# Reordering the end of a latent attention on eight cores: two groups of transposes moved ahead of value products, and one normalisation moved ahead of an addition

## The chip, the cores and the metric

The kernel runs on the 8 cores of one Trainium2 chip, one program for all of them. Cores 0 to 3 are one die, 4 to 7 the other. Each core writes its own 256 rows of the output, and no core waits for another. The metric is the device time of the slowest core in microseconds (us); a time given for a kernel is the median of several runs.

## The reference

Four residual blocks on x of shape (2, 1024, 256), each fed by a layer norm:

```python
x = x + attn_a(layernorm(x))      # linear attention, 16 heads of 16
x = x + ffn(layernorm(x))         # ternary weights, inner size 704
x = x + attn_b(layernorm(x))      # latent causal attention, 16 heads
x = x + ffn(layernorm(x))         # the same weights again
```

The change lies at the end of the third block and at the start of the fourth. In the third, for each head, the scores are masked, `probs = softmax(scores)`, `out = probs @ v`, and the outputs of the 16 heads side by side are multiplied by a projection. The fourth normalises the 256 columns of each row (mean, variance, then `(x - mean) / sqrt(var + eps)`) and runs gate, up and down products.

## The kernel before

Each core holds 1024 rows of one batch as keys and values (8 tiles of 128 rows) and computes the outputs of two query tiles of its own, called tile 0 and tile 1 below (`OWN`, two of the eight). Products are kept near 32-bit accuracy by splitting operands into a high and a low part, so a probability tile has a `p_hi` and a `p_lo`, an output tile an `ot_hi` and an `ot_lo`. Engines run without a common order: every engine has its own instruction stream, written out by hand, and waits on semaphores that others count up. An engine executes its stream in order, so an instruction that waits holds up everything behind it on that engine.

The loop over the heads (PE: L1731 to L1740, VectorE: L1429 to L1436, ScalarE: L1567 to L1579). For head h, query tile 1 sees all 8 key tiles and query tile 0 the first 4. PE makes the scores (`scores(h, 1)`, `scores(h, 0)`), VectorE the masked minima, ScalarE the exponentials (`exps`), and the probabilities must then be turned so that keys lie on partitions. For heads 0 to 14 the 8 blocks of tile 1 are turned by DMA (issued by SP, L1245: `hi_turned`, `lo_turned`), and the 4 blocks of tile 0 by PE (`turn_probs(h, 0)`, group 2). `values(h, 1)` and `values(h, 0)` (L1679) then multiply the turned probabilities by v, three heads later, in 36 matmuls in all. Both write one PSUM bank, `o_b`, which is the same for every head; `keep_output(h)` on VectorE (L1391) multiplies it by the inverse row sums into `o` and counts `o_kept`. So `values(h)` waits until `o_kept` is h, that is until the output of the head before has left the bank:

```python
if h >= 1:
    pe.wait_ge(o_kept, h)
```

For the last head, 15, there is no DMA: PE turns all three groups (`turn_probs(LAST, 1)`: groups 0 and 1, 8 transposes; `turn_probs(LAST, 0)`: group 2, 4 transposes; L1675), ScalarE copies each group to `p_hi` (L1534) and VectorE forms each `p_lo` (`probs_lo(LAST, g)`, L1379). ScalarE copies group 0 only after its exponentials of tile 0 of head 15.

The end of the heads on PE (L1741 to L1779), in this order: values of head 13; the turns of head 15 (L1743, L1744); values of head 14; the transposes of the kept outputs of heads 0 to 13 (7 blocks for each of 2 tiles, L1764), which wait for `o_kept` to be 14; values of head 15; then the output projection (`project_out`, L1754) with the late transposes of heads 14 and 15 (L1773) in between, which counts `y_done` once for each query tile.

The same on VectorE (L1437 to L1457): `keep_output(13)`; the three `probs_lo(LAST, g)`; for n = 0, 1 `keep_output(14 + n)` and `ot_lo` of tile n (L1443); `ot_lo` of the late block (L1446). Then for each own tile: the addition of the projected output to the residual (L1450, it waits for `y_done` and counts `x_added`), the statistics (L151, L158). Behind both tiles come the two normalisations (L174), each waiting for the inverse deviation that GpSimd (POOL, L165 and L167) computes from the statistics.

The start of the last block (`OwnFfn`). PE runs 14 filler transposes (L59), waits for `x_added` of both tiles, transposes tile 0 (`turn_in(0)`, L1086), runs 5 fillers, transposes tile 1; ScalarE copies each to `f_xt_hi` (L1071), VectorE forms `f_xt_lo` (L1046). The gate and up products (L1096) run over both tiles at once, so the first of them waits for both copies.

Of the kernel before, what the change touches and what calls it, by code (L numbers as in the profile page):

```python
# [28 lines left out]
OWN = (0, HALF)  # L29
# [9 lines left out]
H, NOPE, ROPE, DV = 16, 128, 64, 128  # L39
# [102 lines left out]
def statistics(L, dve, norm, tiles, first_slot, count):  # L142

    for n, t in enumerate(tiles):
        tile_statistics(L, norm, t, first_slot + n)
    aggregate(L, dve, norm, range(first_slot, first_slot + len(tiles)), count)
# [23 lines left out]
def normalise(L, dve, norm, tiles, first_slot, rounds):  # L170

    dve.wait_ge(norm.rstd, rounds)
    for s, t in enumerate(tiles, first_slot):
        L.nc.vector.tensor_scalar(L.xn[:, s, :], L.tile(t), L.mv[:, s, 0:1], L.rstd[:, s:s + 1],  # L174
                                  ALU.subtract, ALU.mult).then_inc(norm.out, 1)
# [958 lines left out]
def latent_attention_and_ffn(L):  # L1134
    nc = L.nc
    with ExitStack() as ctx:
# [36 lines left out]
        norm = Norm(sem)  # L1173
# [46 lines left out]
        LAST = H - 1  # L1220
# [97 lines left out]
        def _(dve):  # L1318
# [57 lines left out]
            def probs_lo(h, g):  # L1376
                blocks = slice(g * PER, (g + 1) * PER)
                dve.wait_ge(p_hi_done, counted(h, g))
                nc.vector.tensor_tensor(p_lo[:, h % PT, blocks, :], pt_b[g].rearrange("p (k n) -> p k n", n=P),  # L1379
                                        p_hi[:, h % PT, blocks, :], ALU.subtract).then_inc(p_lo_done, 1)  # L1380
# [10 lines left out]
            def keep_output(h):  # L1391
                dve.wait_ge(pv_done, NOWN * (h + 1))
                dve.wait_ge(r_sum_done, h + 1)
                nc.vector.tensor_tensor(o[:, :, h * RKV:(h + 1) * RKV],  # L1394
                                        o_b[:, 0:NOWN * RKV].rearrange("p (t n) -> p t n", t=NOWN),
                                        r_sum[:, h % PT, :].unsqueeze(2).to_broadcast([P, NOWN, RKV]), ALU.mult
                                        ).then_inc(o_kept, 1)
# [31 lines left out]
            for h in range(1, H):  # L1429
# [4 lines left out]
                    keep_output(h - 3)  # L1434
                masked_half(h, 0)
                probs_lo(h - 1, GROUPS - 1)  # L1436
            keep_output(H - 3)  # L1437
            for g in on_pe(LAST):
                probs_lo(LAST, g)
            for n in range(NOWN):  # L1440
                keep_output(H - NOWN + n)
                dve.wait_ge(ot_hi_done, n + 1)
                nc.vector.tensor_tensor(ot_lo[:, n, 0:KO - 1, :], turned_early(n), ot_hi[:, n, 0:KO - 1, :], ALU.subtract  # L1443
                                        ).then_inc(ot_lo_done, 1)
            dve.wait_ge(ot_hi_done, NOWN + 1)
            nc.vector.tensor_tensor(ot_lo[:, :, KO - 1, :], turned_late, ot_hi[:, :, KO - 1, :], ALU.subtract  # L1446
                                    ).then_inc(ot_lo_done, 1)
            for n, t in enumerate(OWN):
                dve.wait_ge(y_done, n + 1)
                nc.vector.tensor_tensor(L.tile(t), L.tile(t), y_b[n][:, 0:D], ALU.add).then_inc(x_added, 1)  # L1450
                dve.wait_ge(x_added, n + 1)
                statistics(L, dve, norm, [t], n, HALF + n + 1)
            normalise(L, dve, norm, OWN[0:1], 0, 3)
            normalise(L, dve, norm, OWN[1:], 1, 4)
            own_ffn.input_lo(dve, 0)
            own_ffn.input_lo(dve, 1)
# [135 lines left out]
        def _(pe):  # L1592
# [34 lines left out]
            def query(h):  # L1627


                pe.wait_ge(mh_done, h + 1)  # L1630
                if h == 0:
                    pe.wait_ge(nq_lo_done, 2 * NOWN)
                elif h < EARLY:
                    pe.wait_ge(early_q_lo_done, h)
                elif h > EARLY:
                    pe.wait_ge(q_copied, h - EARLY)
                hi, lo = mh_hi[:, h % 2, :], mh_lo[:, h % 2, :]
                full, rest = slice(0, P), slice(P, MW)
                terms = ((hi[:, full], nq_hi[:, 0, :]), (lo[:, full], nq_hi[:, 0, :]), (hi[:, full], nq_lo[:, :]),
                         (hi[:, rest], nq_hi[:, 1, :]), (lo[:, rest], nq_hi[:, 1, :]))  # L1640
                dst = early_q_b if h < EARLY else q_b
                for n, (m, nq) in enumerate(terms):
                    mm = nc.tensor.matmul(dst[:, 0:QN], m, nq, start=(n == 0), stop=(n == len(terms) - 1))
                mm.then_inc(q_done, 1)

            def scores(h, i, halves=range(NOWN)):

                if h < EARLY:
                    pe.wait_ge(early_q_lo_done, h + 1)
                else:  # L1650
                    pe.wait_ge(q_lo_done, h - EARLY + 1)
                if h >= 1 and i == 0:
                    pe.wait_ge(exp_done[0], h)
                elif h >= 2:
                    pe.wait_ge(rows_lo_done, h - 1)
                own = slice(i * P, (i + 1) * P)
                terms = ((q_hi, k_hi), (q_hi, k_lo), (q_lo, k_hi))
                for a in (a for a in halves if a <= i):
                    for n, (q, keys) in enumerate(terms):
                        mm = nc.tensor.matmul(s_b[i][h % 2][:, a, :], q[:, h % 2, own], keys[:, a * CH:(a + 1) * CH],  # L1660
                                              start=(n == 0), stop=(n == len(terms) - 1))
                    mm.then_inc(s_done[i], 1)

            def turn_probs(h, i):
                pe.wait_ge(exp_done[i], h + 1)
                for g in groups_of[i]:
                    if i == 1:
                        pe.wait_ge(rows_lo_done, LAST)
                    elif h >= 1:
                        pe.wait_ge(p_lo_done, h)  # L1670
                    else:
                        pe.wait_ge(early_q_lo_done, EARLY)
                    for n in range(PER):
                        k = g * PER + n
                        mm = nc.tensor.transpose(pt_b[g][:, n * P:(n + 1) * P], probs[:, h % 2, k * P:(k + 1) * P],  # L1675
                                                 L.ident[:, :])
                    mm.then_inc(pt_done, 1)

            def values(h, i):  # L1679
                if h >= 1:  # L1680
                    pe.wait_ge(o_kept, h)
                else:
                    pe.wait_ge(absorbed.c_lo_done, absorbed.NG)
                dst = o_b[:, i * RKV:(i + 1) * RKV]
                last = len(groups_of[i]) * PER - 1
                if i == 1 and h < LAST:
                    pe.wait_ge(hi_turned[h % 2], turns(h))
                    pe.wait_ge(lo_turned[h % 2], turns(h))
                for k in range(last + 1):
                    if k % PER == 0 and (i == 0 or h == LAST):  # L1690
                        pe.wait_ge(p_lo_done, counted(h, groups_of[i][k // PER]))

                    for n, (pr, v) in enumerate(((p_hi, 0), (p_hi, RKV), (p_lo, 0))):
                        mm = nc.tensor.matmul(dst, pr[:, h % PT, first_block[i] + k, :], v16[:, k, v:v + RKV],  # L1694
                                              start=(k == 0 and n == 0), stop=(k == last and n == 2))
                mm.then_inc(pv_done, 1)
# [34 lines left out]
            for h in range(H):  # L1731
                if h >= 1:
                    scores(h, 1)
                    if h >= 3:
                        values(h - 3, 1)
                        values(h - 3, 0)
                    turn_probs(h - 1, 0)
                    scores(h, 0)
                if h + 2 < H:
                    query(h + 2)  # L1740
            values(H - 3, 1)  # L1741
            values(H - 3, 0)
            turn_probs(LAST, 1)  # L1743
            turn_probs(LAST, 0)  # L1744
            values(H - 2, 1)
            values(H - 2, 0)

            def project_out(t, parts, blocks):
                for part in parts:
# [12 lines left out]
            for t in range(NOWN):  # L1762
# [1 line left out]
                    mm = nc.tensor.transpose(L.pair[1 + t][:, k // PER, k % PER * P:(k % PER + 1) * P],  # L1764
                                             o[:, t, k * P:(k + 1) * P], L.ident[:, :])
                mm.then_inc(ot_done, 1)
            values(H - 1, 1)
            values(H - 1, 0)
            project_out(0, range(2), early)
            pe.wait_ge(o_kept, H)  # L1770
            for t in range(NOWN):
# [67 lines left out]
```

## Time and profile before

| quantity | us |
|---|---|
| median of 3 runs (227.23 to 227.75) | 227.71 |
| the profiled execution's own time | 227.97 |
| span of its slowest cores (6 and 7) | 226.2 |
| span of its fastest core (0) | 225.0 |
| PE busy in the span of core 6 | 210.1 |
| VectorE busy in the span of core 6 | 156.7 |

The time of an execution is its slowest core's span and some 1.8 us around it. PE is busy 93% of the span, but busy means here that a matmul is in flight; what an edit is worth is read from the stretch in which it lies, from 193 us to 211 us of the span.

### The profile page before, as it was taken

What the parts mean: (1) busy time and instruction counts of PE and PEld (TensorE: products, weight loads), DVE (VectorE), ACT (ScalarE), POOL (GpSimd) and SP (SyncE); (2) the same over time, 40 slices, a digit from 0 to 9 for tenths busy, and PEclk for the clock granted to TensorE, in tenths of its full rate; (3) what the DMA queues carried; (4) which work ended last, traced back from release to release, by engine and by line L of the source; (5) the groups of instructions that cost most, each with busy time, mean ns of one, the idle gap of its engine ahead of it and who ended that gap; (6) DMA issues with size and microseconds to landing.
All of it is one profiled execution on the core that took longest, in us unless ns stands there. A gap on an engine that the chain in (4) does not pass through costs nothing.

```text
span 226.2 us, 4888 instructions; the slowest of 8 cores (225.0 to 226.2 us)
## 1 busy us (share of the span) xinstructions
PE 210.1 (93%) x1787; PEld 180.8 (80%) x1787; DVE 156.7 (69%) x393; ACT 128.6 (57%) x270; POOL 91.9 (41%) x157
## 2 busy tenths in 40 slices
PE   6769999888999999999999988999999999799994
PEld 6559988686888988887788666888888987699893
DVE  3655321896578365667879679999999999674453
ACT  2532766635534333344375379899899898643351
POOL 4417399443020000900465636775766745102000
PEclk9997999999999999999999999999999999999998
DMA  6979695001993000000000014959969799500001
GB/s 140 271 205 198 122 212 122 2 4 32 313 269 131 0 0 3 0 1 0 4 0 0 3 44 100 135 120 148 91 149 143 83 145 141 116 4 0 3 0 46
DMA packets 54776, 19.80 MB, mean 88 GB/s; under 512 B 44384, under 2 KB 54752, under 8 KB 54752
## 3 DMA queue, kind: packets, MB, share of 16 engines
q1 hardware_dynamic: 54752, 19.49, 44.6%
q8 instruction: 14, 0.23, 0.5%
q14 instruction: 10, 0.08, 0.1%
HBM read 11.36 MB, written 0.26 MB: 51 GB/s over the span
## 4 chain that ended last, share of the span: by engine, by line
DVE 24%; PE 18%; issue 5%; DMA 2%; POOL 1%; ACT 1%; DVEq 0%; POOLq 0%
DVE wide L1387 7%; DVE pair L1371 5%; DVE b_half_min L1362 4%; PE pair L1096 3%; DVE b_p_lo L1379 3%; PE pair L1754 2%; DMA b_p_lo<-wide 2%; PE pair L1611 2%; PE one L759 2%; PE one L1105 2%; PE one L1694 1%; PE pair L772 1%; DVE b_neg_max L1371 1%; DVE wide L1394 1%; PE pair L1600 1%
## 5 line engine op out<-in xcount | busy, mean ns | idle before, releaser
L1660 PE MATMUL pair<-b_kq 128*128 128x512 f32 x144 | 40.3, 405 | 2.2 <-DVE wide L1387 1.8
L1660 PEld LDWEIGHTS pair<-b_kq 128*128 128x128 f32 x144 | 24.7, 189 | 6.7 <-POOL b_kq L1282 1.5
L165 POOL TENSOR_TENSOR ln_var_eps<-ln_mv,eps 128x1 f32<-128x1 f32 (+3 forms) x13 | 2.6, 199 | 57.3 <-DVE ln_mv L158 57.2
L1694 PEld LDWEIGHTS one<-b_v,b_p_hi 128*128 128x128 f16 x384 | 17.4, 98 | 5.3 <-issue 5.3
L1694 PE MATMUL one<-b_v,b_p_hi 128*128 128x64 f16 x384 | 19.1, 193 | 1.4 <-DMA b_p_lo<-wide 1.4
L1525 ACT ACTIVATE pair<-pair,b_neg_max 128x1024 f32<-128x1024 f32 x15 | 16.3, 1088 | 5.8 <-DVE b_neg_max L1371 5.8
L1694 PE MATMUL one<-b_v,b_p_lo 128*128 128x64 f16 x192 | 18.5, 193 | 0.0
L1387 DVE TENSOR_TENSOR wide<-pair,wide 128x1024 f16<-128x1024 f32 x15 | 18.3, 1220 | 0.0
L967 PE MATMUL pair<-f_xt_hi,gu_hi 128*128 128x512 f32 x44 | 17.6, 400 | 0.3 <-ACT f_xt_hi L923 0.3
L930 ACT ACTIVATE f_gate<-pair,gate_s 128x512 f32<-128x512 f32 (+1 forms) x12 | 8.3, 689 | 16.8 <-PE pair L967 16.8
L967 PE MATMUL pair<-f_xt_hi,gu_lo 128*128 128x512 f32 x44 | 17.4, 396 | 0.0
L1694 PEld LDWEIGHTS one<-b_v,b_p_lo 128*128 128x128 f16 x192 | 17.0, 98 | 0.0
L873 DVE SCALAR_TENSOR_TENSOR f_hid<-pair,up_s,f_gate 128x512 f32<-128x512 f32 (+1 forms) x12 | 9.0, 748 | 9.5 <-ACT f_gate L930 9.5
L1544 ACT ACTIVATE wide<-pair 128x1024 f16<-128x1024 f32 x15 | 15.4, 1024 | 0.0
L933 ACT ACTIVATE f_h_hi<-f_hid 128x512 fp32r<-128x512 f32 (+1 forms) x12 | 7.6, 631 | 12.8 <-DVE f_hid L873 12.8
L1371 DVE CUSTOM_DVE_ANT_0 pair<-pair,mask,b_half_min 128x512 f32<-128x512 f32 x16 | 12.1, 759 | 2.7 <-PE pair L1660 0.5
L982 PE MATMUL one<-dn_hi,f_h_hi 128*128 128x256 f32 x48 | 13.5, 287 | 0.1
L967 PE MATMUL pair<-f_xt_lo,gu_hi 128*128 128x512 f32 x44 | 13.5, 395 | 0.0
L1290 POOL TENSOR_TENSOR b_r_sum<-b_row_sum,b_minus_one 128x2 f32<-128x2 f32 x16 | 11.1, 697 | 5.6 <-ACT wide L1525 5.6
L1280 POOL CAST b_kq<-b_q_raw 128x256 fp32r<-128x256 f32 x14 | 5.6, 399 | 19.1 <-ACT b_q_raw L1511 19.1
L982 PE MATMUL one<-dn_lo,f_h_hi 128*128 128x256 f32 x48 | 13.2, 281 | 0.0
L1525 ACT ACTIVATE wide<-pair,b_neg_max 128x512 f32<-128x512 f32 (+1 forms) x17 | 12.1, 711 | 1.0 <-DVE b_neg_max L1371 1.0
(221 smaller groups left out, 625.7 us busy)
## 6 DMA issues: line engine op xcount, KB each, us to landing
wide<-in_w_proj SPq DMA_DIRECT2D x1, 2048.0 KB, 13.7
wide<-in_w_dq_nope_t SPq DMA_DIRECT2D x1, 1536.0 KB, 8.1
x_res<-in_x SPq DMA_DIRECT2D x3, 256.0 KB, 6.6
wide<-in_gate_t SPq DMA_DIRECT2D x2, 320.0 KB, 6.3
wide<-in_up_t SPq DMA_DIRECT2D x2, 320.0 KB, 4.3
wide<-in_down_t SPq DMA_DIRECT2D x1, 640.0 KB, 6.1
w_dk<-in_w_dk_nope_t SPq DMA_DIRECT2D x1, 512.0 KB, 9.6
w_dv<-in_w_dv_t SPq DMA_DIRECT2D x1, 512.0 KB, 11.3
```

The source lines that it names most:

```text
L873: nc.vector.scalar_tensor_tensor(out=hid[rows, t % 2, :], in0=up[rows, :], scalar=L.up_s[rows, t:t + 1], in1=gate[rows, t % 2, :], op0=ALU ...
L930: nc.scalar.activation(gate[to, t % 2, :], g_b[t % 2][rows, :], ACT.Silu, scale=L.gate_s[rows, t:t + 1]).then_inc(gated, 1)
L967: mm = nc.tensor.matmul(dst, wt[:, kk, w], xt[:, kk, chunk(c)], start=(part == 0 and kk == 0 and n == 0), stop=(part == 1 and kk == KD - 1))
L982: mm = nc.tensor.matmul(y_of(i), h[:, t, i * P:(i + 1) * P], w[:, t, :], start=(t == 0 and n == 0 and i % 2 == 0), stop=(t == FT and n == ...
L1290: nc.gpsimd.tensor_tensor(r_sum[:, h % PT, :], row_sum[:, h % PT, :], minus_one[:, :], ALU.pow).then_inc(r_sum_done, 1)
L1362: nc.vector.tensor_reduce(half_min[:, h % 2:h % 2 + 1], s_b[1][h % 2][:, 0, :], AX_X, ALU.min).then_inc(half_min_done, 1)
L1371: nc.vector.tensor_tensor_reduce(out=s, in0=s, in1=L.mask[:, :, :].rearrange("p r n -> p (r n)"), scale=1.0, scalar=half_min[:, h % 2:h % ...
L1387: nc.vector.tensor_tensor(rows_lo[:, h % 2, :], s_b[1][h % 2].rearrange("p a n -> p (a n)"), rows_hi[:, h % 2, :], ALU.subtract).then_inc( ...
L1525: nc.scalar.activation(dst, src, ACT.Exp, scale=-1.0, bias=neg_max[:, h % 2, i:i + 1], accum_out=row_sum[:, h % PT, i:i + 1]).then_inc(exp ...
L1544: nc.scalar.activation(rows_hi[:, h % 2, :], s_b[1][h % 2].rearrange("p a n -> p (a n)"), ACT.Copy).then_inc(rows_hi_done, 1)
L1660: mm = nc.tensor.matmul(s_b[i][h % 2][:, a, :], q[:, h % 2, own], keys[:, a * CH:(a + 1) * CH], start=(n == 0), stop=(n == len(terms) - 1))
L1694: mm = nc.tensor.matmul(dst, pr[:, h % PT, first_block[i] + k, :], v16[:, k, v:v + RKV], start=(k == 0 and n == 0), stop=(k == last and n ...
```

## The change

It has two parts. On PE, `turn_probs(LAST, 1)` goes in front of the values of head 13, and the values of head 14 go behind the transposes of the kept outputs, directly in front of those of head 15. VectorE's `keep_output(13)` goes behind the first of the three `probs_lo(LAST, g)`. In the second part, also on VectorE, the normalisation of tile 0 goes from behind both tiles' statistics to the place in front of the addition of tile 1. No instruction is added or removed.

```diff
@@ VectorE
-            keep_output(H - 3)
             for g in on_pe(LAST):
                 probs_lo(LAST, g)
+                if g == 0:
+                    keep_output(H - 3)
             for n in range(NOWN):
                 keep_output(H - NOWN + n)
                 dve.wait_ge(ot_hi_done, n + 1)
...
             for n, t in enumerate(OWN):
+                if n == 1:
+                    normalise(L, dve, norm, OWN[0:1], 0, 3)
                 dve.wait_ge(y_done, n + 1)
                 nc.vector.tensor_tensor(L.tile(t), L.tile(t), y_b[n][:, 0:D], ALU.add).then_inc(x_added, 1)
                 dve.wait_ge(x_added, n + 1)
                 statistics(L, dve, norm, [t], n, HALF + n + 1)
-            normalise(L, dve, norm, OWN[0:1], 0, 3)
             normalise(L, dve, norm, OWN[1:], 1, 4)
@@ PE
+            turn_probs(LAST, 1)
             values(H - 3, 1)
             values(H - 3, 0)
-            turn_probs(LAST, 1)
             turn_probs(LAST, 0)
-            values(H - 2, 1)
-            values(H - 2, 0)
...
-            values(H - 1, 1)
-            values(H - 1, 0)
+            for h in (H - 2, H - 1):
+                values(h, 1)
+                values(h, 0)
             project_out(0, range(2), early)
```

## Rows read from the trace of the kernel before

**Rows 1.** Spans and granted TensorE clock of the cores (1.000 is 2.4 GHz).

```profile
core 6: 226.2 us, clock 0.990
core 7: 226.2 us, clock 0.985
```

**Rows 2.** Chain that ended last, core 6: start us, us, what.

```profile
190.09 5.28 DMA b_p_lo<-wide
...
195.50 1.21 PE one L1694 x36
196.71 0.91 PE pair L1675 x8
197.62 0.44 PE one L1675 x4
198.05 1.05 PE one L1694 x36
199.10 1.56 PE pair L1764 x14
200.67 1.05 PE one L1694 x36
```

**Rows 3.** Timeline of PE, core 6: start us, us, instructions [idle before <-releaser].

```profile
195.50 0.22 PE L1694 MATMUL one<-b_v,b_p_hi 128*128 128x64 f16 x2 [1.43 <-DMA b_p_lo<-wide]
```

**Rows 4.** Timeline of ScalarE, core 6, around the last head.

```profile
194.15 0.19 ACT L1525 ACTIVATION_READ_ACCUMULATOR wide<-pair,b_neg_max 128x1 f32 x1
194.24 0.59 ACT L1534 ACTIVATE b_p_hi<-one 128x512 f16<-128x512 f32 x1
...
195.66 0.19 ACT L1525 ACTIVATION_READ_ACCUMULATOR wide<-pair,b_neg_max 128x1 f32 x1
197.22 1.09 ACT L1534 ACTIVATE b_p_hi<-pair 128x512 f16<-128x512 f32 x2 [1.36 <-PE pair L1675]
```

**Rows 5.** Timeline of VectorE, core 6, around the last head.

```profile
196.75 0.29 DVE L1394 TENSOR_TENSOR wide<-one,b_r_sum 128x128 f32<-128x128 f32 x1 [1.16 <-PE one L1694]
197.85 1.29 DVE L1379 TENSOR_TENSOR b_p_lo<-pair,b_p_hi 128x512 f16<-128x512 f32 x2 [0.81 <-ACT b_p_hi L1534]
199.05 0.68 DVE L1379 TENSOR_TENSOR b_p_lo<-one,b_p_hi 128x512 f16<-128x512 f32 x1
```

**Rows 6.** Timelines of PE and of ScalarE, core 7, around the last head.

```profile
195.48 0.22 PE L1694 MATMUL one<-b_v,b_p_hi 128*128 128x64 f16 x2 [1.06 <-DMA b_p_lo<-wide]
...
196.01 0.19 ACT L1525 ACTIVATION_READ_ACCUMULATOR wide<-pair,b_neg_max 128x1 f32 x1
```

**Rows 7.** Timeline of VectorE, core 6, from the addition of tile 1.

```profile
207.54 0.42 DVE L1450 TENSOR_TENSOR x_res<-x_res,pair 128x256 f32<-128x256 f32 x1 [0.83 <-PE pair L1754]
...
208.56 0.38 DVE L174 TENSOR_SCALAR ln_xn<-x_res,ln_mv,ln_rstd 128x256 f32<-128x256 f32 x1
209.66 0.41 DVE L174 TENSOR_SCALAR ln_xn<-x_res,ln_mv,ln_rstd 128x256 f32<-128x256 f32 x1 [0.72 <-POOL ln_rstd L167]
209.99 0.42 DVE L1046 TENSOR_TENSOR f_xt_lo<-pair,f_xt_hi 128x256 fp32r<-128x256 f32 x1
```

**Rows 8.** Timeline of POOL, core 6: the inverse deviations of tiles 0 and 1.

```profile
207.06 0.56 POOL L167 TENSOR_TENSOR ln_rstd<-ln_var_eps,minus_half 128x1 f32<-128x1 f32 x1
...
209.06 0.56 POOL L167 TENSOR_TENSOR ln_rstd<-ln_var_eps,minus_half 128x1 f32<-128x1 f32 x1
```

**Rows 9.** Timeline of PE, core 6, at the start of the last block.

```profile
210.13 0.44 PE L1086 MATMUL pair<-ident,ln_xn 128*128 128x128 f32 x2
211.04 0.50 PE L1096 MATMUL pair<-f_xt_hi,gu_hi 128*128 128x256 f32 x2 [0.47 <-ACT f_xt_hi L1071]
```

**Rows 10.** Windows, core 6: stretch, us, busy by engine, PEclk, DMA share, GB/s.

```profile
13.60:15.60 2.00, 0.01 (x1) 0.00 (x0) 0.02 (x1) 1.47 (x4) 0.44 (x1) 1.00 0.89 237
17.00:20.00 3.00, 3.00 (x14) 2.81 (x13) 2.37 (x9) 0.66 (x2) 1.84 (x6) 0.50 0.90 226
210.30:211.30 1.00, 0.53 (x4) 0.29 (x4) 0.39 (x2) 0.38 (x1) 0.00 (x0) 1.00 0.00 0
```

## The prediction

> **What bounds the kernel now.** I read the spans of the cores first: cores 6 and 7 end last, level at 226.2 us [rows 1]. The time is theirs, so every step below is worked out for both. Then the chain of waits of core 6, from 190 us on: it leaves the loop over the heads through the DMA that turns the low probabilities of head 13, lands at 195.37, and goes over to PE, which then works without a gap through values 13, the two turns of head 15, values 14, the 14 output transposes and values 15 [rows 2]. So in this stretch PE's own order is the path, and it begins with a wait: PE's timeline shows it idle for 1.43 us before 195.50, its last scores done at 194.07 [rows 3]. From 207.5 us on the path is another: the addition of tile 1 on VectorE, its statistics, its inverse deviation on POOL, its normalisation, its transpose, its copy, the first gate product [rows 7 to 9].
>
> **Part 1: PE's order.** I call T the start of values 13 (195.50 on core 6). Before, values 15 begin at T + 5.01: they end at 200.67 + 1.05 = 201.72, and such a group of 36 lasts 1.21 us from its first start to its last end [rows 2].
>
> What leaves the path: the 8 transposes of groups 0 and 1, 0.91 us [rows 2]. They need the exponentials of tile 1 of head 15, done at 194.15 + 0.19 = 194.34 [rows 4], and fit into the idle time, 194.40 to 195.31, ahead of T. Here the gain is 0.91.
>
> What comes onto it: two waits for VectorE that something covered until now.
>
> First, the output transposes wait for `keep_output(13)`. Before, values 14 lay in between. Now only the 4 transposes of group 2 do, over at T + 1.05 + 0.44 = 196.99. `keep_output(13)` needs the end of values 13 (it started at T + 1.25, 196.75 [rows 5]), but it now stands behind `probs_lo(LAST, 0)`, which waits for ScalarE's copy of group 0. ScalarE takes that up after its exponentials of tile 0; a copy starts 0.09 us after the accumulator read ahead of it (194.15, 194.24), so at 195.66 + 0.09 = 195.75 [rows 4]. `probs_lo` follows 0.63 us behind the start of its copy (197.22, 197.85), and the next instruction 0.60 us behind that (1.20 us for two) [rows 4, 5]: `keep_output(13)` starts at 196.98, not 196.75. It takes 0.29 [rows 5], and PE follows 0.06 behind a VectorE end (tile 1: 209.66 + 0.41, then 210.13 [rows 7, 9]). The transposes start at 197.33, after 0.34 us of idle PE.
>
> Second, values 15 now follow values 14 directly, through one bank. The transposes take 1.56 [rows 2], so values 14 run from 198.89; their DMA's landing is not in question, since before they started at 197.89 without a wait. `keep_output(14)` starts 1.25 after values 14 do (200.14), takes 0.29, and 0.06 later values 15 start: 200.49. That is 0.55 us of idle PE which the 1.56 us of transposes covered before. The Trainium skill has a rule that speaks against this edit (Perfetto Trace Analysis, Optimizing Tensor Performance, Matmuls): independent groups of matmuls should rotate through PSUM banks, so that the eviction of one overlaps the next; without that rule's effect part 1 would come to -0.91 + 0.34 = -0.57.
>
> No row shows PE waiting for `keep_output`, so each of the two handshakes is bounded: from below by 0.06 (VectorE to PE, above), from above by 0.13 (the DMA's landing at 195.37 to 195.50 [rows 2]). I take 0.06, the same pair of engines; the other end adds 0.07 twice.
>
> Sum for core 6: -0.91 + 0.34 + 0.55 = **-0.02**. Nothing is left of the gain.
>
> Core 7 is worse off. Its T is 195.48, but its wait for the DMA was only 1.06 us, so its scores ended at 194.42, and its exponentials end 0.35 us later than on core 6 (196.01 against 195.66) [rows 3, 4, 6]. The chain over `probs_lo(LAST, 0)` and not T sets the end there, so values 15 start 0.35 after core 6's, at 200.84, against 195.48 + 5.01 = 200.49: **+0.35**. On a core whose DMA lands late, T sets the end instead: T + 1.25 + 0.35 + 1.56 + 1.25 + 0.35 = T + 4.76, a gain of **0.25**, the most that this part can give.
>
> The rest of part 1 costs nothing. ScalarE copies `ot_hi` of tile 0 earlier than before; `ot_lo` of tile 0 stays behind `keep_output(14)` on VectorE, thus about where it was, and the projection's first products, which need only high parts, hide it as before. SP and POOL get no new order, and the last DMAs are issued from signals ahead of all this.
>
> **Part 2: VectorE's order.** The addition of tile 1 starts at 207.54, when PE is done [rows 7]. In front of it now stands the normalisation of tile 0, which needs POOL's result. Tile 1 gives the lag: the power starts at 209.06, its normalisation at 209.66, so 0.60; tile 0's power starts at 207.06, so its normalisation starts at 207.66 [rows 7, 8]. The next VectorE instruction follows a normalisation by 0.33 (209.66, 209.99) [rows 7], so the addition starts at 207.99: **+0.45**. Queued behind it on VectorE are tile 1's statistics and normalisation, and POOL, PE (`turn_in(1)`) and ScalarE wait for these in turn; PE stood idle for 0.47 us for the copy of tile 1 before its first gate product at 211.04 [rows 9]. All 0.45 goes through. What is gained is tile 0's normalisation 0.90 us earlier (208.56 to 207.66), and nobody needs it: the first product waits for both tiles.
>
> **Sum.** Core 6: -0.02 + 0.45 = +0.43, core 7: +0.35 + 0.45 = +0.80. The profiled execution (227.97 us, span 226.2) becomes 228.4 by core 6 and 228.8 by core 7. It stands 0.26 above the median of 227.71; on the median the two give 228.14 and 228.51. Which sort of core ends last will vary, since T depends on when a DMA lands, so I take +0.6: **228.3 us**. About 0.3%, 0.68 us, is what a measurement of this kernel tells from no change; the forecast lies just inside it, on the slow side.
>
> **Rivals.**
> 1. Slower: the late core decides. Mechanism: the chain exponentials, `p_hi`, `probs_lo(LAST, 0)`, `keep_output(13)` replaces the DMA as what the output transposes wait for. It decides where PE's wait before values 13 is under 1.4 us; core 7 is such a core [rows 6], core 6 sits on the edge. Price +0.80, with both handshakes at their upper end +0.94: 228.5 to 228.7.
> 2. The clock falls as the last block starts. On core 6 PE once had nothing to do for 2 us, at a granted 1.00 throughout, and from 17 to 20 us the clock was at 0.50, 1.2 GHz [rows 10]. PE's pause before the first gate product grows by at least 0.45. Against it: before, the clock stayed at 1.00 in the window with PE half busy there [rows 10]. Three us at half speed lose 1.5, on top of the +0.6: 229.8. The Trainium skill (TensorE: Matmul & The Clock Gate, The HAM clock gate) holds that idleness halves this clock; by that rule too the danger is here.
> 3. The DMA lands late on the deciding core: part 1 gives its 0.25, total +0.20, 227.9. For it: PE's wait varied between the two cores from 1.06 to 1.43. Against it: both last cores lay at or under the edge.
> 4. Faster: both waits for `keep_output` prove free and the addition of tile 1 isn't on the path, so that the 0.91 stays: 226.8. For it only that the removed work was wholly on the chain [rows 2]; against it, the idle 0.47 before the gate product [rows 9], which shows tile 1 as the late one.
>
> **How the numbers follow.** Forecast 0.42, rival 1 0.30, rival 2 0.06, rival 3 0.14, rival 4 0.08. The range reaches from short of rival 3 (and below it half of the spread of the runs shown, 0.26) to rival 1 on the profiled execution's own time with its handshakes: 227.6 to 229.0. Within 0.3%: the forecast and rival 3, 0.56. Slower: rivals 1 and 2, 0.36. Faster: rival 4, 0.08.
>
> **What would show it.** In the trace of the changed kernel: the 8 transposes of L1675 inside the former idle time; an idle PE of about 0.3 before L1764 and of about 0.55 before the last group of L1694, both released by VectorE's L1394; values 15 starting within 0.1 us of 5.0 after values 13, later on cores that wait short for the DMA; the addition of tile 1 starting 0.33 after the normalisation of tile 0, some 0.45 behind PE's end; the first gate product late by as much. I am wrong if values 15 follow values 14 without a gap, if the addition of tile 1 still starts within 0.1 us of PE's last projection, or if the granted clock leaves 1.00 in the last block.

## The result, and the profile after

The changed kernel takes 229.34 us (median; the runs compared lie between 228.78 and 229.51), the kernel before 227.72 beside it. The ratio is 1.0063 [1.0046, 1.0080]: slower by 1.43 us [1.05, 1.82]. The 229.34 counts two executions of some 250 us in which one die's cores had a lower granted clock; the ratios and intervals leave such executions out, and the median of the other four is 229.03. A second, later comparison of the same two kernels gave 1.0049 [1.0032, 1.0066], 1.11 us [0.73, 1.50]. The prediction had 228.3, +0.6, and a range up to 229.0; the time lies above the range, by little when the four executions are taken alone, and the change of 1.43 is more than twice the one forecast.

Spans of the two cores of the changed kernel that end last, against [rows 1]:

```profile
core 5: 227.7 us, clock 1.000
core 6: 227.8 us, clock 1.000
```

Timeline of PE in the changed kernel, core 6, around the last head and at the start of the last block (start us, us, instructions, [idle before, and what ended it]; line numbers are up to three higher than before):

```profile
194.33 0.94 PE L1662 MATMUL pair<-b_kq 128*128 128x512 f32 x3
195.62 1.09 PE L1677 MATMUL pair<-ident,wide 128*128 128x128 f32 x8 [0.34 <-ACT wide L1527]
196.55 0.22 PE L1696 MATMUL one<-b_v,b_p_hi 128*128 128x64 f16 x2
...
197.60 0.63 PE L1677 MATMUL one<-ident,wide 128*128 128x128 f32 x4
198.54 1.75 PE L1764 MATMUL pair<-ident,wide 128*128 128x128 f32 x14 [0.31 <-DVE wide L1394]
200.13 0.22 PE L1696 MATMUL one<-b_v,b_p_hi 128*128 128x64 f16 x2
...
201.73 0.23 PE L1696 MATMUL one<-b_v,b_p_hi 128*128 128x64 f16 x2 [0.39 <-DVE wide L1394]
...
211.72 0.44 PE L1086 MATMUL pair<-ident,ln_xn 128*128 128x128 f32 x2 [0.68 <-DVE ln_xn L174]
212.63 0.50 PE L1096 MATMUL pair<-f_xt_hi,gu_hi 128*128 128x256 f32 x2 [0.47 <-ACT f_xt_hi L1071]
```

I call S the end of the last scores, here 194.33 + 0.94 = 195.27. The wait for head 13's DMA, 1.43 us in [rows 3], is gone: PE idles 0.34 for the exponentials, turns groups 0 and 1, and starts values 13 at S + 1.28. In its place stand the two waits that the prediction named, both ended by `keep_output` (L1394): 0.31 ahead of the output transposes, 0.39 ahead of values 15. The same three idle times, to 0.02 us, stand on all eight cores.

Timeline of VectorE, same kernel and core: the three `probs_lo` of head 15 with `keep_output(13)` behind the first, `keep_output(14)`, then the tail and the last addition.

```profile
197.60 0.69 DVE L1379 TENSOR_TENSOR b_p_lo<-pair,b_p_hi 128x512 f16<-128x512 f32 x1 [0.79 <-ACT b_p_hi L1536]
198.21 0.28 DVE L1394 TENSOR_TENSOR wide<-one,b_r_sum 128x128 f32<-128x128 f32 x1
198.40 0.68 DVE L1379 TENSOR_TENSOR b_p_lo<-pair,b_p_hi 128x512 f16<-128x512 f32 x1
...
201.38 0.29 DVE L1394 TENSOR_TENSOR wide<-one,b_r_sum 128x128 f32<-128x128 f32 x1 [1.69 <-PE one L1696]
...
208.89 0.41 DVE L174 TENSOR_SCALAR ln_xn<-x_res,ln_mv,ln_rstd 128x256 f32<-128x256 f32 x1 [0.94 <-POOL ln_rstd L167]
209.22 0.41 DVE L1453 TENSOR_TENSOR x_res<-x_res,pair 128x256 f32<-128x256 f32 x1
...
211.25 0.41 DVE L174 TENSOR_SCALAR ln_xn<-x_res,ln_mv,ln_rstd 128x256 f32<-128x256 f32 x1 [0.94 <-POOL ln_rstd L167]
...
224.64 0.75 DVE L1065 TENSOR_TENSOR x_res<-x_res,one 128x256 f32<-128x256 f32 x2 [0.61 <-PE one L1105]
```

`keep_output(13)` stands behind `probs_lo(LAST, 0)`, which waited for ScalarE: the chain of rival 1. Further down VectorE waits 0.94 us for POOL, and the addition of tile 1 follows tile 0's normalisation by 0.33. It used to start when PE was done [rows 7].

Windows of the changed kernel, core 6, at the start of the last block (stretch, us, busy by engine, PEclk, DMA share, GB/s), beside the last of [rows 10]:

```profile
210.30:211.30 1.00, 0.73 (x7) 0.49 (x5) 0.06 (x2) 0.38 (x1) 0.75 (x2) 1.00 0.06 16
211.70:214.70 3.00, 2.51 (x19) 2.27 (x20) 0.72 (x2) 0.74 (x2) 0.00 (x0) 1.00 0.00 0
```

The granted clock stays at 1.00, 2.4 GHz.

**The measure of the experiments.** When a core reaches S varies by 2 to 3 us from core to core (192.45 to 194.42 before, 192.47 to 195.36 in the changed kernel), so besides the ratio I use a time that this doesn't touch: from S to the start of the last addition on VectorE (here 224.64 - 195.27 = 29.37), averaged over the eight cores of a profile. Part 1 and part 2 both lie inside it.

### The profile page after: what moved, and what is told of

Read it like the earlier page. It is cut to its first block, busy times and chain, and to the rows that moved or that the text cites. A ratio compares the mean times of both kernels' runs of the same rounds, so it can differ in the third digit from the quotient of the medians.

```text
span 227.8 us, 4888 instructions; the slowest of 8 cores (224.7 to 227.8 us)
## 1 busy us (share of the span) xinstructions
PE 211.4 (93%) x1787; PEld 181.6 (80%) x1787; DVE 156.9 (69%) x393; ACT 128.7 (57%) x270; POOL 91.7 (40%) x157
## 4 chain that ended last, share of the span: by engine, by line
DVE 24%; PE 18%; issue 5%; DMA 3%; POOL 1%; ACT 1%; DVEq 0%; POOLq 0%; ACTq 0%
DVE wide L1387 6%; DVE pair L1371 5%; DVE b_half_min L1362 4%; PE pair L1096 4%; DMA b_p_lo<-wide 3%; DVE b_p_lo L1379 3%; PE pair L1613 2%; PE one L759 2%; PE one L1105 2%; PE pair L1754 2%; PE one L1696 2%; PE pair L772 1%; DVE wide L1394 1%; DVE b_neg_max L1371 1%; PE pair L1662 1%
## 5 line engine op out<-in xcount | busy, mean ns | idle before, releaser
L151 DVE BATCH_NORM_STATS2 ln_stats<-x_res 128x6 f32<-128x256 f32 x26 | 9.8, 417 | 4.4 <-DMA x_res<-in_x 4.3
```

Source lines behind the costliest of these rows:

```text
L151: L.nc.vector.bn_stats(L.stats[:, slot, :], L.tile(t)).then_inc(norm.stats, 1)
```

## The experiments

Theory: the two waits for `keep_output` cost more than the earlier turns give, since PE's wait ahead of values 13 is shorter in most executions than in the one profile of before. Rivals: that profile was typical and the loss lies elsewhere (in the loop, in the DMAs, in part 2). The expectations call the theory A and the rival of the loops B; the way "from S to the end" ends at the last addition. In experiment 1 theory A has an addition, that the wait is short on a core whose loop a late DMA held up. Each ratio is against the kernel before; "way" is the mean S to last addition, right to 0.01 us.

| kernel | ratio [95%] | way, us (lowest to highest core) |
|---|---|---|
| before, the profile predicted from | | 28.77 (28.42 to 29.11) |
| before, again | 0.9989 [0.9971, 1.0007] | 28.41 (28.10 to 28.75) |
| before, four more profiles | | 28.36, 28.24, 28.26, 28.27 (27.97 to 28.70) |
| changed | 1.0063 [1.0046, 1.0080] | 29.25 (29.15 to 29.42) |
| changed, again | 1.0049 [1.0032, 1.0066] | 29.25 (29.21 to 29.34) |
| part 2 alone | 1.0029 [1.0011, 1.0046] | 28.80 (28.38 to 29.23) |
| part 1 alone | 1.0030 [1.0015, 1.0045] | 28.86 (28.78 to 28.98) |
| turns alone | 0.9995 [0.9980, 1.0010] | 28.37 (27.99 to 28.71) |
| part 1, keep first | 1.0022 [1.0002, 1.0043] | 28.58 (28.44 to 28.76) |
| part 1, other bank | 1.0001 [0.9982, 1.0021] | 28.34 (28.22 to 28.56) |
| part 1, both | 0.9975 [0.9961, 0.9989] | 27.98 (27.85 to 28.18) |
| no waits | 0.9997 [0.9977, 1.0018] | 28.03 (27.92 to 28.11) |
| no waits, filled | 0.9969 [0.9947, 0.9990] | 27.63 (27.51 to 27.73) |
| filled, again | 0.9969 [0.9952, 0.9985] | 27.67 (27.51 to 27.85) |

**1. The kernel before, again.** No edit.

> The kernel before, once more, to see how its cores differ. S is the end of the last scores on a core, T the start of values 13. Theory A (the wait was no free room on the core that ends last): where the loop over the heads is held up by a late DMA, T - S is small (under 0.6 us), and the old order, ending at T + 5.01, makes up for it, so the core that ends last is within 0.5 us of the others although its S is up to 2 us later than theirs; time within 0.3% of before. Theory B (what was lost beyond +0.6 us came from loops that only the changed kernel holds up): heads 11 to 13 take 4.2 us each on every core, as in the first profile, and T - S stays at 1.06 to 1.76 us.

The interval holds 1. The way is 0.36 us shorter than in the profile predicted from: the start of values 13 lies 0.37 to 1.39 us behind S, against 1.06 to 1.76, which speaks against B. The addition to A fell too: on core 6 a loop period of 5.22 us shows a loop held up, and its wait is 1.15; the short waits, 0.39 and 0.37, are on cores 2 and 7, whose periods stayed at 4.19.

**2. Part 2 alone.**

```diff
             for n, t in enumerate(OWN):
+                if n == 1:
+                    normalise(L, dve, norm, OWN[0:1], 0, 3)
...
-            normalise(L, dve, norm, OWN[0:1], 0, 3)
```

> Part 2 alone: only the normalisation of tile 0 in front of the addition of tile 1. Both theories: the addition of tile 1 starts 0.45 us later and everything behind it too, +0.4 to +0.5 us, ratio 1.002. If the part costs nothing, ratio 1.000 and the addition still starts within 0.1 us of PE's last projection.

VectorE's timeline, core 6 of this kernel:

```profile
207.37 0.41 DVE L174 TENSOR_SCALAR ln_xn<-x_res,ln_mv,ln_rstd 128x256 f32<-128x256 f32 x1 [0.94 <-POOL ln_rstd L167]
207.70 0.41 DVE L1452 TENSOR_TENSOR x_res<-x_res,pair 128x256 f32<-128x256 f32 x1
...
209.74 0.41 DVE L174 TENSOR_SCALAR ln_xn<-x_res,ln_mv,ln_rstd 128x256 f32<-128x256 f32 x1 [0.94 <-POOL ln_rstd L167]
```

Slower by 0.66 us [0.25, 1.05], an interval that holds the forecast 0.45. From the traces the part is worth 29.25 - 28.86 = 0.39 (changed against part 1 alone). That is a little under the forecast 0.45, for a reason that the rows show: tile 1's normalisation follows its addition after 2.04 us here, after 209.66 - 207.54 = 2.12 before [rows 7], when tile 0's normalisation stood between them.

**3. Part 1 alone.** The changed kernel with the normalisation where it was before.

> Part 1 alone: the order on PE and keep_output(13) behind the first probs_lo; the normalisation where it was. Theory A: +0.8 to +1.2 us (the measured 1.4 less 0.45), with the distance from S to the end of the kernel the same on all cores within 0.2 us, whatever their S. Theory B: -0.1 to +0.4 us, unless heads 11 to 13 are held up, which then is seen in the loop.

Slower by 0.68 us [0.34, 1.02], with PE's idle times of the changed kernel: 0.33, 0.31 and 0.39. The time lies between what A and B expected. The way agrees with A: it is the same on all cores within 0.2 us. And the parts add up, 0.68 + 0.66 = 1.34, against 1.43 and 1.11 for both.

**4. The turns alone.**

```diff
+            turn_probs(LAST, 1)
             values(H - 3, 1)
             values(H - 3, 0)
-            turn_probs(LAST, 1)
```

> Only the 8 transposes of groups 0 and 1 of head 15 go in front of values 13; values 14 stay ahead of the output transposes and VectorE's order stays. Values 13 then start at the later of T and S + 1.25. Theory A: the core that ends last has a T - S of about 0.2 to 0.5, so it gains nothing or loses up to 0.25: -0.1 to +0.3 us. Theory B: T - S is 1.06 to 1.43 on the last cores, the gain is 0.6 to 0.8 us: ratio 0.997.

No difference, where the whole 0.91 us would have been 0.9960. PE's timeline, core 5:

```profile
193.85 1.09 PE L1675 MATMUL pair<-ident,wide 128*128 128x128 f32 x8 [0.33 <-ACT wide L1525]
...
196.97 0.22 PE L1694 MATMUL one<-b_v,b_p_hi 128*128 128x64 f16 x2 [0.51 <-DMA b_p_lo<-wide]
```

The turns do lie in the idle time, but values 13 start later by what was not idle (1.26 to 1.39 us behind S), and on six of the cores values 14 then wait 0.15 to 0.51 us for the next head's DMA. In the changed kernel the output transposes stand there, so that it doesn't show.

**5. Part 1 with `keep_output(13)` first.** It goes back in front of the three `probs_lo`, as before the change.

> Part 1 alone, with keep_output(13) back in front of the three probs_lo of head 15. If the output transposes wait for VectorE's order, they start 0.4 us earlier and the way from S (the end of the last scores) to the end falls from 28.8 to 28.4 us; time 0.3 us over before. If they wait for values 13 anyway, nothing changes: 28.8 us, and 0.7 over before.

**6. Part 1 with values 15 in another bank.**

```diff
-                if h >= 1:
+                if h == LAST:
+                    pe.wait_ge(p_lo_done, counted(h, 1))
+                elif h >= 1:
                     pe.wait_ge(o_kept, h)
...
-                dst = o_b[:, i * RKV:(i + 1) * RKV]
+                dst = (o_b if h < LAST else pt_b[1])[:, i * RKV:(i + 1) * RKV]
```

`keep_output(15)` reads its sums from the other bank too.

> Part 1 alone, with the values of head 15 written to the PSUM bank of group 1 instead of the one that head 14 uses, so that they don't wait for keep_output(14). If that wait is the rest of part 1's loss, the idle time of PE ahead of values 15 is gone, the way from S to the end falls from 28.8 to about 28.25 us, and the time is 0.1 to 0.3 us over before. If the wait is hidden or is replaced by another, 28.8 us.

**7. Part 1 with both edits.**

> Part 1 alone, with keep_output(13) in front of the probs_lo and the values of head 15 in the other bank: both waits that part 1 brought are taken away. If they are its whole loss, the two gains add: 28.86 - 0.28 - 0.51 = 28.1 us from S to the end, 0.3 to 0.5 us faster than before. If another wait takes their place, 28.3 us or more.

PE's timelines of core 6, first of the kernel with keep first, then with the other bank, then with both; each shows the output transposes and the start of values 15.

```profile
196.68 1.75 PE L1762 MATMUL pair<-ident,wide 128*128 128x128 f32 x14
...
199.86 0.23 PE L1694 MATMUL one<-b_v,b_p_hi 128*128 128x64 f16 x2 [0.39 <-DVE wide L1394]
```

```profile
196.12 1.75 PE L1765 MATMUL pair<-ident,wide 128*128 128x128 f32 x14 [0.31 <-DVE wide L1394]
...
198.75 0.22 PE L1697 MATMUL pair<-b_v,b_p_hi 128*128 128x64 f16 x2
```

```profile
195.58 1.75 PE L1764 MATMUL pair<-ident,wide 128*128 128x128 f32 x14
...
198.21 0.22 PE L1696 MATMUL pair<-b_v,b_p_hi 128*128 128x64 f16 x2
```

Each edit takes away its own wait and no other. Against part 1 alone (28.86) they shorten the way by 0.28 and 0.52; together 0.88, a little more than the sum. In time the first still loses 0.50 us [0.05, 0.98], where 0.3 was expected, and the second nothing that its interval shows. With both waits gone the reordering is faster than before, by 0.57 us [0.25, 0.89]: the two waits are the whole loss of part 1. The Trainium skill's rule that independent groups of matmuls should rotate through PSUM banks (Perfetto Trace Analysis, Optimizing Tensor Performance, Matmuls) and the second edit agree: another bank, and the 0.39 us of idle time is gone.

**8. No waits.** The kernel before with the turns early, and the output transposes cut in two so that one part stands behind each value group: six of tile 0 ahead of values 14, eight behind them. The helper `turn_out` and the loop that it replaces are left out here.

```diff
+            pe.wait_ge(o_kept, H - 2 * HEADS_OF_BLOCK)
+            pe.wait_ge(q_copied, H - EARLY)
+            turn_probs(LAST, 1)
             values(H - 3, 1)
             values(H - 3, 0)
-            turn_probs(LAST, 1)
             turn_probs(LAST, 0)
+            turn_out(0, range(0, 6))
             values(H - 2, 1)
             values(H - 2, 0)
...
             pe.wait_ge(o_kept, H - HEADS_OF_BLOCK)
+            turn_out(0, range(6, 7)).then_inc(ot_done, 1)
+            turn_out(1, early).then_inc(ot_done, 1)
             values(H - 1, 1)
```

> The kernel before with the turns of groups 0 and 1 ahead of values 13, and 6 of the 14 output transposes (heads 0 to 11 of tile 0) between the turn of group 2 and values 14, the other 8 between values 14 and 15: every wait for keep_output and for the DMA of head 14 has other work in front of it. Theory A: values 15 start 5.35 us after S on every core, the way from S to the end is 27.7 us, against 28.1 to 29.1 before: 0.4 to 0.8 us faster, ratio 0.997 to 0.998. If the DMAs of heads 13 and 14 are what sets the end on the last core, no gain: 1.000.

**9. No waits, filled,** and the same again: two transposes of tile 1 go in front of the turns, into the idle time that is left there, and so no longer stand behind values 14.

```diff
+            turn_out(1, range(4, 6))
             turn_probs(LAST, 1)
```

> As the kernel before this one, with two more of the output transposes (heads 8 to 11 of tile 1) in the 0.33 us in which PE waits for the exponentials before the turns: 0.2 us less again, 27.5 us from S to the end, ratio 0.996 to 0.997. If PE's work isn't the path there, as the kernel before this one.

> The fastest of the kernels so far once more (turns ahead of values 13, output transposes spread over PE's waits): 27.6 us from S to the end on every core; ratio 0.9955 to 0.998. If the first measurement was chance, 0.999 to 1.001.

PE's timelines of core 6, of the first kernel and then of the second:

```profile
193.09 1.07 PE L1675 MATMUL pair<-ident,wide 128*128 128x128 f32 x8 [0.53 <-DVE wide L1394]
```

```profile
192.00 0.38 PE L1744 MATMUL pair<-ident,wide 128*128 128x128 f32 x2
192.50 1.09 PE L1675 MATMUL pair<-ident,wide 128*128 128x128 f32 x8
```

The first gained nothing that its interval shows, though its way is 0.28 us shorter than the mean of the five later profiles of before (28.31). PE idles 0.53 us ahead of the turns, where the exponentials alone ask 0.33. The view names `keep_output(12)`, but the wait added there is for a count of 12, which `keep_output(11)` reaches a head earlier, and in the second kernel the same wait holds up nothing: its two transposes start at 192.00, ahead of the end of the scores. Where the other 0.2 us go was not shown. The second kernel fills the time with work that needs nothing from head 15, and beats the kernel before: 0.9969 twice, 0.7 us under its time.

**10. The changed kernel again.**

> The whole change once more, against more runs of before. The ways from S to the end give 0.39 us for part 2 and 0.2 to 0.5 us for part 1 on the cores that end last, 0.6 to 0.9 together. If the rest of the first measurement (1.4 us) came from loops held up by late DMAs that any of the kernels can meet, the ratio is 1.003 to 1.0045 now. If the change itself brings them, heads 12 and 13 are held up again (over 4.6 us) on one of the last cores and the ratio is again 1.006 or more.

Its ratio, 1.0049, lies between the two that were expected, and its interval reaches into both. No loop was held up: heads 12 and 13 take under 4.2 us on all cores. All eight cores lie within 0.13 us of each other in the way. The mean span of all cores, over the executions compared, grew from 224.49 to 225.53 us, by 1.04.

**11. Four more profiles of the kernel before.** No edit.

> The kernel before, one look more, for the start of values 13 behind the last scores (T less S). If the first profile of before lay at the high end (theory): mostly under 1.0 us, and 28.2 to 28.5 us as the mean way from the last scores to the last addition. If it was typical (rival): 1.06 to 1.8 us, and 28.7 to 28.9 us.

> The kernel before again. Theory: T less S mostly under 1.0 us, mean way 28.2 to 28.5 us from the last scores to the last addition. Rival: 1.06 to 1.8 us, mean way 28.7 to 28.9 us.

> The kernel before again, for the spread between executions. Theory: T less S mostly under 1.0 us, mean way 28.2 to 28.5 us. Rival: T less S 1.06 to 1.8 us, mean way 28.7 to 28.9 us.

> The kernel before again, the last look. Theory: T less S mostly under 1.0 us, mean way 28.2 to 28.5 us. Rival: T less S 1.06 to 1.8 us, mean way 28.7 to 28.9 us.

PE's timelines in the first of them, start of values 13, cores 0 to 7 in this order:

```profile
193.21 0.22 PE L1694 MATMUL one<-b_v,b_p_hi 128*128 128x64 f16 x2 [0.41 <-DVE wide L1394]
...
194.00 0.23 PE L1694 MATMUL one<-b_v,b_p_hi 128*128 128x64 f16 x2 [0.37 <-DVE wide L1394]
...
192.66 0.22 PE L1694 MATMUL one<-b_v,b_p_hi 128*128 128x64 f16 x2 [0.83 <-DMA b_p_lo<-wide]
...
194.75 0.22 PE L1694 MATMUL one<-b_v,b_p_hi 128*128 128x64 f16 x2 [0.88 <-DMA b_p_lo<-wide]
...
193.76 0.22 PE L1694 MATMUL one<-b_v,b_p_hi 128*128 128x64 f16 x2 [0.94 <-DMA b_p_lo<-wide]
...
193.93 0.22 PE L1694 MATMUL one<-b_v,b_p_hi 128*128 128x64 f16 x2 [1.18 <-DMA b_p_lo<-wide]
...
193.70 0.22 PE L1694 MATMUL one<-b_v,b_p_hi 128*128 128x64 f16 x2 [1.05 <-DMA b_p_lo<-wide]
...
194.44 0.22 PE L1694 MATMUL one<-b_v,b_p_hi 128*128 128x64 f16 x2 [0.79 <-DMA b_p_lo<-wide]
```

The theory stands. T lies 0.81, 0.73, 0.77 and 0.73 us behind S in the mean of the four profiles, 0.93 in the first repeat, 1.40 in the profile predicted from. Where the DMA lands in time, PE waits for `keep_output(12)` instead, and its 0.37 is the shortest wait of all.

## Why the prediction was wrong

**The step that failed is the first term of part 1**, the turns "fit into the idle time [...] ahead of T. Here the gain is 0.91". T minus S was read from one execution as 1.43 and 1.06, and that execution had, in the mean, the longest waits of the six that I have now. With the mean of the other five profiles, 0.80, the sum's own arithmetic goes on as it stands: the new way puts values 15 at S + 6.42 by the chain on core 7 (200.84 - 194.42), the old way at S + 0.80 + 5.01 = S + 5.81. Part 1 is then +0.61, not -0.02 or +0.35, and with part 2 +1.06. The traces give 29.25 - 28.31 = +0.94 (28.31: the mean of those five profiles of before), and for part 1 alone 28.86 - 28.31 = +0.55. The 0.06 less comes mostly from the old way: where T is earliest, values 14 start 2.6 to 2.7 and not 2.4 us after values 13, so that values 15 lie at S + 5.88 in the mean of those 40 cores. Against the one profile predicted from, whose mean wait is 1.40, the same arithmetic gives 6.42 - 1.40 - 5.01 + 0.45 = +0.46, and the traces 29.25 - 28.77 = +0.48: the wait was mis-sized, not the arithmetic behind it.

**The new way ended where it was forecast.** Values 15 start at S + 6.46 in the changed kernel (201.73 - 195.27), 0.04 beside the forecast. Its start was not as forecast: values 13 no longer wait for T but follow the turns, at S + 1.28, and so the sign that values 15 start within 0.1 us of 5.0 after values 13 missed (201.73 - 196.55 = 5.18). The chain over `probs_lo(LAST, 0)` made up for that. The two waits came where they were placed, on the releaser named. They show as 0.31 and 0.39 of idle time, since the view counts it from the modelled end of the last matmul. In the terms of the sum the first is 198.54 - 197.60 - 0.44 = 0.50 for a forecast 0.34, longer by the earlier start of values 13. The second: values 14 to values 15 take 201.73 - 200.13 = 1.60, against 1.05 in a row without a wait [rows 2], which is the forecast 0.55.

**Part 2 was right in its path**, with +0.39 for +0.45. The delay went through to the first gate product but for 0.09 us: from the addition to the product it takes 212.63 - 209.22 = 3.41 us, against 211.04 - 207.54 = 3.50 before [rows 7, 9].

**Rival 1 was the mechanism, not an exception.** The prediction let the late core decide only where PE's wait was under 1.4 us, which it saw on core 7 and not on core 6. In the five further profiles it is 1.39 or less on all 40 cores. Besides, 1.4 is the wait at which part 1 costs nothing (6.42 - 5.01); by the prediction's own rows the chain decides up to 196.98 - 1.25 - 194.07 = 1.66, on core 6 too. So the chain over `probs_lo(LAST, 0)` decides on every core of the changed kernel, its price was not +0.80 but +1.06 by the same rows, and the range, made as it was from 227.97 and both handshakes, would have reached 229.17 in place of 228.91.

**Rivals 2, 3 and 4 fell.** The clock: PE's pause did not change the granted 1.00. A pause of 0.68 us and one of 0.47 behind it left it alone. The Trainium skill (TensorE: Matmul & The Clock Gate, The HAM clock gate) has it that idleness halves this clock; no run here shows that in this stretch. The late DMA: on no core in the two profiles of the changed kernel do values 13 wait for it. The free waits: each of them costs what experiments 5 to 7 took away.

**What stays open.** The +0.94 of the traces lies inside the interval of the second comparison, [0.73, 1.50], and below that of the first, [1.05, 1.82]. In the profiled execution of the first the loops of cores 5 and 6, which end last, were held up; this holds for other kernels too (below), and no trace exists of the other runs of that comparison, so whether it is the 0.1 us or more that is missing was not shown. The five later profiles of before come from other comparisons than the first.

## What to carry to other kernels

Work moved into a wait is worth what the wait leaves in most executions, and a wait that ends with a DMA's landing differs from one execution and core to the next: read it in several, and take as its lower bound the other releaser of the same instruction. Here the profile of before had that bound on VectorE's timeline of core 6, where `keep_output(12)` ends at 194.10 + 0.28 = 194.38, 0.06 ahead of the shortest start, S + 0.37:

```profile
194.10 0.28 DVE L1394 TENSOR_TENSOR wide<-one,b_r_sum 128x128 f32<-128x128 f32 x1
```

And two blocks that hand over through one buffer want independent work between them: taking it away cost 0.5 us, and distributing it, one piece behind each value group and one piece ahead of the first wait, gained 0.7.

## What the runs showed of the hardware

The landing time of one and the same DMA varies far more than I had thought. In the changed kernel, core 6, the DMA of head 10's low part (its issue, then its time to landing), and VectorE's next two starts of `wide` in the loop:

```profile
L1245 SPq DMA_TRANSPOSE b_p_lo<-wide x1: 1275/1275/1275, 177.2 to 177.2; - x1
...
DMA to landing us min/median/max: 7.5/7.5/7.5
```

```profile
180.11 1.22 DVE L1387 TENSOR_TENSOR wide<-pair,wide 128x1024 f16<-128x1024 f32 x1
184.80 1.23 DVE L1387 TENSOR_TENSOR wide<-pair,wide 128x1024 f16<-128x1024 f32 x1 [0.35 <-DMA b_p_lo<-wide]
```

Of the 15 such DMAs on this core eleven land 2.7 to 3.0 us after their issue. This one took 7.5, and the loop's period grew from 4.19 us to 4.69 and then 5.26. The change is not needed for it: in the second of the four later profiles of the kernel before, core 0 had the same DMA landing after 6.9 us and a period of 5.09, and the repeat of the changed kernel had none. The DMA of head 13's low part, which ends the wait ahead of T, landed 4.9 to 5.6 us after its issue on the eight cores of the profile predicted from, and 2.8 to 5.2 on the 40 cores of the five others. What holds these transfers up was not looked into.
